# Field rows in DRAM kept eightfold, and one 128-partition transfer per step

**Trace summary.** How to read it: one execution, slowest core, us unless ns; L and a number is a source line. 1 busy time by engine, 2 the same in 40 slices (tenths; PEclk the granted TensorE clock), 3 DMA queues, 4 the chain that set the end, 5 groups by cost and what they waited for, 6 DMA issues and landing times.

```text
span 852.6 us, 8821 instructions
## 1 busy us (share of the span) xinstructions
PE 789.4 (93%) x2546; PEld 443.2 (52%) x2546; DVE 627.0 (74%) x512; ACT 356.5 (42%) x539; POOL 512.4 (60%) x400
## 2 busy tenths in 40 slices
PE   1038999999999999999999999999999999999997
PEld 1025555555555555555555555555655556555554
DVE  3026788877587788887887787877887878876674
ACT  0025444444544434444544444554544445444421
POOL 6767705776677756877567767777567773333210
PEclk9999999999999999999999999999999999999999
DMA  6009999999899998999999999999989988999992
GB/s 195 7 10 225 231 241 244 246 232 216 203 224 233 225 216 200 228 228 226 219 215 228 228 223 208 230 231 218 241 201 230 242 202 208 235 229 209 228 217 49
DMA packets 65805, 177.38 MB, mean 208 GB/s; under 512 B 17422, under 2 KB 22798, under 8 KB 65655
## 3 DMA queue, kind: packets, MB, share of 16 engines
q1 hardware_dynamic: 55799, 174.55, 89.1%
q0 software_dynamic: 9984, 2.58, 2.9%
HBM read 174.43 MB, written 2.63 MB: 208 GB/s over the span
## 4 chain that ended last, share of the span: by engine, by line
PE 82%; POOL 10%; issue 5%; DMA 1%; ACT 1%; DVE 1%; POOLq 0%; DVEq 0%; ACTq 0%
PE psum L756 55%; PE psum L766 9%; POOL rows L424 7%; PE psum L738 6%; PE psum L773 5%; POOL zl L429 2%; PE psum L713 2%; PE psum L731 2%; PE psum L789 2%; PE psum L721 1%; DMA rows<-tbl_dram,ids_now 1%; PE psum L781 1%; PE psum L685 0%; ACT zh L611 0%; ACT squares L610 0%
## 5 line engine op out<-in xcount | busy, mean ns | idle before, releaser
L756 PE MATMUL psum<-products,w 128*128 128x512 f32 x1216 | 552.6, 593 | 2.1 <-DVE products L496 2.1
L496 DVE TENSOR_TENSOR products<-products,psum 128x1024 f32<-128x1024 f32 x320 | 379.6, 1218 | 62.9 <-DMA products<-x_dram 56.9
L424 POOL DMA_INDIRECT rows<-tbl_dram,ids_now x312 | 311.2, 997 | 121.1 <-issue 93.6
L756 PEld LDWEIGHTS psum<-products,w 128*128 128x128 f32 x1216 | 230.6, 190 | 229.5 <-issue 201.2
L429 POOL TENSOR_TENSOR zl<-squares,zh 128x1024 fp32r<-128x1024 f32 x84 | 201.0, 2394 | 178.6 <-ACT zh L611 173.8
L610 ACT ACTIVATE squares<-psum 128x1024 f32<-128x1024 f32 (+1 forms) x128 | 117.3, 917 | 86.9 <-PE psum L738 86.5
L611 ACT ACTIVATE zh<-psum 128x1024 fp32r<-128x1024 f32 (+1 forms) x128 | 117.1, 915 | 0.0
L738 PE MATMUL psum<-xsel,sel 104*128 104x512 f32 (+1 forms) x224 | 111.5, 568 | 1.9 <-DVE xsel L486 1.9
L513 DVE TENSOR_TENSOR zh<-products,zh 64x512 fp32r<-64x512 f32 x32 | 67.2, 2098 | 60.3 <-ACT zh L617 60.0
L635 ACT ACTIVATE maps<-psum 128x512 f32<-128x512 f32 x32 | 19.1, 597 | 179.7 <-PE psum L756 169.4
L766 PE MATMUL psum<-zh,w0h 128*128 128x512 f32 x192 | 81.8, 426 | 0.2 <-ACT zh L611 0.2
(11 more groups left out here) (48 smaller groups left out, 338.0 us busy)
## 6 DMA issues: line engine op xcount, KB each, us to landing
products<-x_dram SPq DMA_DIRECT2D x640, 256.0 KB, 7.4
rows<-tbl_dram,ids_now POOLq DMA_INDIRECT x312
x_dram<-xrows SPq DMA_DIRECT2D x32, 80.0 KB
w<-w_dram SPq DMA_DIRECT2D x1, 1280.0 KB, 9.3
top<-top_dram SPq DMA_DIRECT2D x2, 512.0 KB, 10.5
squares<-w0a_dram SPq DMA_DIRECT2D x1, 448.0 KB, 3.2
products<-w0b_dram SPq DMA_DIRECT2D x1, 448.0 KB, 4.1
maps<-sel_dram SPq DMA_DIRECT2D x1, 364.0 KB
```

Of the source, the lines that this page charges most:

```text
L424: pool.indirect_dma_start(rows[:, f * DIM:(f + 1) * DIM], None, tables[f], bass.IndirectOffsetOnAxis(ap=ids_now[:, f:f + 1], axis=0)).then ...
L496: dve.tensor_tensor(to, to, hid[:, tile % 2:tile % 2 + 1, :].to_broadcast([P, PAIR, COLS]), ALU.mult).then_inc(multiplied, 1)
L756: ins = pe.matmul(acc[tile % 2], w1[:, c + n, :], products[:, prod(e), n * COLS:(n + 1) * COLS], start=(opens(e) and n == 0), stop=(closes ...
```

**Starting point.**

| what | before |
|---|---|
| time, median of 3 runs | 854.89 us (854.66 to 855.26) |
| the profiled execution: time, span | 854.4 us, 852.6 us |
| TensorE busy | 789.4 us, 93% of the span |
| VectorE busy | 627.0 us, 74% |
| ScalarE busy | 356.5 us, 42% |
| GpSimd busy | 512.4 us, 60% |
| DMA moved | 177.38 MB, mean 208 GB/s |
| granted TensorE clock, mean | 0.998 |

**Reference program.**

```python
e  = stack of 39 table rows per sample      # x0: (1024, 39, 16), tables gathered by ids
z0 = einsum('bid,bjd->bdij', x0, x0)        # all pairs of fields
cur0 = relu(einsum('bdk,kl->bld', z0, W0))  # 128 maps
next_h, direct0 = split(cur0, 2, axis=1)    # 64 maps each
z1 = einsum('bid,bjd->bdij', x0, next_h)    # 39 fields x 64 maps, for each dim and sample
cur1 = relu(einsum('bdk,kl->bld', z1, W1))
z = sum(concatenate([direct0, cur1], 1), -1)
h = relu(concatenate([z, dense_ctx], 1) @ W_top1 + b_top1)
y = relu(h @ W_top2 + b_top2) @ W_top3
```

**Modification.** Every field row is written to DRAM eight times, by two transfers a tile (even rows, odd rows). The layout in DRAM is by pairs of neighbouring fields, so a step takes four neighbouring fields: two for partitions 0 to 63, two for partitions 64 to 127. One transfer fills all 128 partitions of a step: its source has sixteen rows of 4 KB (two pairs by eight copies), each for eight neighbouring partitions. The second store of a tile also waits for the store of the tile before it, in place of a wait in the last step's spread. SyncE comes to the store one event earlier (STORE_LAG). The rows of W1 and the repeated field follow the new order; TensorE, VectorE and ScalarE do the same operations as before.

```diff
@@ -40,9 +40,16 @@
 PART = DIM - DT
 
 
+
 CH1 = -(-FIELDS // 2)
+STEPS1 = CH1 // PAIR
 FPAD = 2 * CH1
 HALF = CH1 - 1
+LAST = FPAD - 3
+
+
+ENGINES = 16
+COPIES = ENGINES // 2
 
 
 LOW_AT = 64
@@ -74,7 +81,7 @@
 LOW_LEAD = 1
 LOW_LAG = 2
 SPREAD_LEAD = 6
-STORE_LAG = 0
+STORE_LAG = -1
 RELU_LAG = 3
 SUM_LAG = RELU_LAG + 3
 
@@ -274,7 +281,7 @@
         b1 = sb("b1", [P, TOP1 // P])
         b2 = sb("b2", [P, TOP2 // P])
         y_row = sb("y_row", [1, P + BATCH])
-        x_dram = nc.dram_tensor("x_dram", (RING, 2, CH1, COLS), F32, kind="Internal").ap()
+        x_dram = nc.dram_tensor("x_dram", (RING, 2 * STEPS1, COPIES, PAIR, COLS), F32, kind="Internal").ap()
 
         stage_sel = maps[:].rearrange("p a d b -> p (a d b)")[0:KR, 0:CH0 * P]
         stage_w0a = squares[:].rearrange("p a c -> p (a c)")[:, 0:CH0 * MAPS]
@@ -369,21 +376,22 @@
                 was = user_before(e, "steps1", NPROD)
                 if was is not None:
                     wait_read(sp, was, i)
-                if opens(e) and tile == 0:
-                    sp.wait_ge(x_stored[0], 16)
-                for h in range(2):
-                    if h and closes(e) and tile + 1 < TILES:
-
-                        sp.wait_ge(x_stored[(tile + 1) % RING], 16 * ((tile + 1) // RING + 1) + i * 16)
-                    src = x_dram[tile % RING, h, c:c + PAIR, :]
-                    sp.dma_start(products[h * NEXT:h * NEXT + NEXT, prod(e), :].rearrange("p (n c) -> p n c", n=PAIR),
-                                 src.partition_broadcast(NEXT)).then_inc(spread[prod(e)], 16)
+                if opens(e) and tile in (0, TILES - 1):
+                    sp.wait_ge(x_stored[tile % RING], 32 * (tile // RING + 1))
+                src = x_dram[tile % RING, c:c + 2].rearrange("h r n c -> (h r) (n c)")
+                src = bass.AP(src.tensor, src.offset, [src.ap[0], (0, P // ENGINES), src.ap[1]])
+                sp.dma_start(products[:, prod(e), :], src).then_inc(spread[prod(e)], 16)
 
             def store_x(e, i):
                 tile = events[e][1]
                 sp.wait_ge(copied, through("copies", e, i))
-                sp.dma_start(x_dram[tile % RING].rearrange("h n c -> (h n) c"),
-                             xrows[:, tile % XRING, :]).then_inc(x_stored[tile % RING], 16)
+                for n in range(PAIR):
+                    if n and tile >= 2:
+
+                        sp.wait_ge(x_stored[(tile - 1) % RING], 32 * ((tile - 1) // RING + 1) + i * 32)
+                    src = xrows[n:FPAD:PAIR, tile % XRING, :]
+                    src = bass.AP(src.tensor, src.offset, [src.ap[0], (0, COPIES), src.ap[1]])
+                    sp.dma_start(x_dram[tile % RING, :, :, n, :], src).then_inc(x_stored[tile % RING], 16)
 
             def load_dense(b, i):
                 src = dense_in[b] if isinstance(i, int) else dense_in[bass.ds(b + i, 1)].rearrange("a d n -> (a d) n")
@@ -477,7 +485,7 @@
                     flat = ids_all[:].rearrange("p b f -> p (b f)")
                     dve.tensor_copy(ids_now[:], flat[:, at:at + FIELDS] if isinstance(i, int) else
                                     flat[:, bass.ds(at, FIELDS)])
-                dve.tensor_copy(rows_kept[:, :, FIELDS:FPAD], rows_df[:, :, HALF:HALF + 1])
+                dve.tensor_copy(rows_kept[:, :, FIELDS:FPAD], rows_df[:, :, LAST:LAST + 1])
                 dve.tensor_copy(rows_kept[:, :, 0:FIELDS], rows_df).then_inc(laid_out, 1)
 
             def split_x(e, i):
@@ -491,7 +499,7 @@
                 if opens(e):
                     dve.wait_ge(hid_ready, tile + 1 + i * QUARTERS)
                 uses = sum(k in LAYER1 and prod(x) == prod(e) for x, (k, _, _) in enumerate(events[:e + 1]))
-                dve.wait_ge(spread[prod(e)], 32 * uses + i * (32 * a_block["steps1"] // NPROD))
+                dve.wait_ge(spread[prod(e)], 16 * uses + i * (16 * a_block["steps1"] // NPROD))
                 to = products[:, prod(e), :].rearrange("p (a b) -> p a b", a=PAIR)
                 dve.tensor_tensor(to, to, hid[:, tile % 2:tile % 2 + 1, :].to_broadcast([P, PAIR, COLS]),
                                   ALU.mult).then_inc(multiplied, 1)
@@ -595,7 +603,7 @@
                 act.copy(xsel[0:FPAD, tile % XSEL, :], slot_of(e)[0:FPAD, 0, :])
                 if tile >= XRING:
                     n = (tile - XRING) // RING + 1
-                    act.wait_ge(x_stored[(tile - XRING) % RING], 16 * n + i * 16)
+                    act.wait_ge(x_stored[(tile - XRING) % RING], 32 * n + i * 32)
                 act.copy(xrows[:, tile % XRING, :], slot_of(e)[0:FPAD, 0, :]).then_inc(copied, 1)
 
             def square(e, i):
@@ -833,8 +841,10 @@
     w0 = np.asarray(inputs["L0_rec_W0"])
     w1 = np.asarray(inputs["L0_rec_W1"])
     a, b = weight_rows()
-    w1_at = (np.arange(CH1)[None, :] + CH1 * (np.arange(P)[:, None] // NEXT)) * NEXT + np.arange(P)[:, None] % NEXT
-    w1_at[NEXT:, HALF] = w1_at[:NEXT, HALF]
+    c, half = np.arange(CH1)[None, :], np.arange(P)[:, None] // NEXT
+    field = c // PAIR * 2 * PAIR + half * PAIR + c % PAIR
+    field[field >= FIELDS] = LAST
+    w1_at = field * NEXT + np.arange(P)[:, None] % NEXT
     t1 = np.asarray(inputs["W_top1"])
     top1 = np.zeros((P, 2, TOP1), t1.dtype)
     top1[:, 0] = t1[NEXT:NEXT + MAPS]
```

**Outcome.** Change in run time: +6.0%.

The changed kernel takes 905.42 us (median of 4 runs, 904.0 to 909.86), against 854.78 us before on the same chip: a ratio of 1.0604, 95% interval 1.0571 to 1.0637. It is slower by 50.6 us. Times are medians of the fast runs; a run over 1.5% above the fastest of its kernel is left out. The profiled execution took 909.86 us, with a span of 908.0 us and a mean granted clock of 0.996.

The account below looks back on a forecast made before the run. It took TensorE to bound the kernel from about 57 us on. Some 5 us won in all and 1 to 3 in tile 0, less about 1 for the longer store, made some 6 us: 849 us, range 842 to 866.

Parts of the forecast that it names:

- TensorE bounds the kernel: From about 57 us on TensorE sets the time, busy throughout from 260 to 760 us but not always at its best rate.
- The first spread behind the store lands 7.8 us after it: At a tile's store (426.19 us), the next tile's first spread lands at 434 us; TensorE needs it near 436.
- these 6.8 us: From about 427 us, the next tile's first spread takes 2.2 + 1.8 + 2.8 us (the last is latency).
- the 2.8 us of latency: Last term in the sum for the first spread behind the store, added to 427 + 2.2 + 1.8 to give 434 us.
- A margin of 2 us: At the store, the next tile's first spread is there at 434 us and TensorE needs it near 436.
- Spreads get faster: In each step, sixteen different DRAM rows instead of two shared ones cut a spread from 2.3 to 1.8 us.
- TensorE would win some 5 us in the loop and 1 to 3 in the first tile: TensorE's lost rate comes back: about 2.1 us in 160 to 260 us, less later; 1 to 3 us in tile 0.
- short stalls: TensorE's 320 instructions in 160 to 260 us against 327 in 660 to 760 us, read as short hidden stalls.
- It ends slower if full DMA engines cannot take 17.9 MB more: If same-row reads did not hold spreads: 80 us more transfers, a third or so exposed, about 880 us; chance of slower 0.27.

**Why the prediction was wrong.**

The main cause of the 50.6 us: the store that SyncE issues once a tile, eight times as large and one event earlier in its queue, stands in front of the first spread of the tile that TensorE comes to next (a spread is the transfer that brings a step's field rows), and that spread comes too late for TensorE: in 24 of 32 tiles TensorE starts within 0.15 us of the product being ready, in the kernel before in one. The store put back by one event alone, with all eight copies, took 867.2 us instead of 905.4; the store cut to one copy from the fifth tile on, alone, took 869.8; both together, from the first tile on, took 858.1, against 855.2 for the kernel before on that chip. Each edit alone restores TensorE's rate over 260 to 760 us (1615 and 1625 instructions; the changed kernel did 1515, the kernel before 1619). So the loss in the loop needs both, and is not a sum of two costs.

1. *TensorE bounds the kernel.* True of the kernel before; after the change it no longer held. After the change the chain that ended last is 54% TensorE and 24% DMA; before it was 82% and 1%.

2. *The first spread behind the store lands 7.8 us after it (426.2 to 434), TensorE needs it near 436, so it fits, narrowly.* This is the step that failed. VectorE could start on it only 9.2 us after the store was issued (456.50 to 465.67). The spread was issued 1.8 us after the store, where the forecast had allowed 0.8: the two stores took SyncE 1.66 us to issue, the one before 0.28. From the spread's issue to its use were 7.4 us, not 6.8. Of the three terms in these 6.8 us, the 2.8 us of latency stand in no row; with one copy stored, a spread was used 5.0 us after its issue, where 1.8 for the transfer and 2.8 make 4.6, so these two were not far off. And the sum left out that VectorE must multiply the step, 1.22 us, before TensorE has it: 10.4 us, against the 10 us that the forecast's own two times left (426.2 to 436). A margin of 2 us was a miss of about half a us in this tile, and then the steps behind it came 2.0 to 2.5 us apart while TensorE needs one in 1.7 us, so that the stall grew. (A small misreading beside it: SyncE's last issue before the old store began at 418.08 and ended at 419.16.) The first and last stores in SyncE's queue lie 782 us apart after (58.1 to 840.9, less 0.8 for the second half of the last one) and 731 us before (56.5 to 787.5): 51 us in 31 intervals, on average 1.65 us a tile.

3. *Spreads get faster, 1.8 us a step instead of 2.3, since each engine has its own row.* The size was wrong, and the direction is not shown for the rows alone. With the same big stores, put back by one event, shared rows in two transfers took 879.9 us, and own rows (sixteen source rows, each for eight partitions) in one transfer 867.2 us; the two differ in the number of transfers too. Where the store was small, no difference showed: 222 GB/s with own rows and 223 with shared ones, both at a share of 0.99, with TensorE at the same rate. In the changed kernel, steps that queue behind each other came 2.0 to 2.5 us apart. The estimate took the rate from the loads at the start, 140 GB/s at a share of 0.49, and scaled it to a full share; no run here moved such bytes at 286 GB/s.

4. *TensorE would win some 5 us in the loop and 1 to 3 in the first tile.* It won nothing, because nothing was lost there. The forecast read 320 instructions in one stretch of 100 us and 327 in another as short stalls. But from the ninth tile to the thirteenth, first matmul of the second layer to first matmul, TensorE took 97.35 us in the kernel before (264.96 to 362.31) and 97.32 us with own rows, a small store and the old place (268.73 to 366.05), and the four tiles after them as long. In 160 to 260 us only one tile was slow, 26.7 us instead of 25.0, and there VectorE waited 8.8 us for gathered table rows, not for field rows. VectorE's waits for field rows, 56.9 us before and 77.0 us with own rows and a small store, did not set TensorE's rate. At the start the larger stores cost 3.5 us: from the laying out of the first rows to the first product are 20.0 us after and 16.4 us before.

5. *It ends slower if full DMA engines cannot take 17.9 MB more, about 880 us.* The right side with the wrong mechanism. With the store put back by one event the engines took those bytes at 244 GB/s, and that kernel needs 867.2 us. In the changed kernel they moved 231 GB/s at a share of 0.93 over 260 to 760 us, with a hole at the store (0.42 in 456 to 460 us).

What stays open: why the last 2.8 us remain between the kernel with both edits (858.1) and the kernel before (its trace is 0.8 us later at the first rows, and 2.4 us slower in the seventh tile, where the granted clock was 0.79 in 230 to 238 us instead of 1.00); whether own rows or single transfers save time where the big store is carried; and how much a store carried by all sixteen engines would have spared, which was not tried.

**What to carry to other kernels.**

A transfer that feeds the bounding engine must be timed from the moment the queue ahead of it can move, through every transfer in front of it and every engine behind it, to the moment of use; here 640 KB and 1.4 us more of issuing ahead of a spread, with 1.22 us of VectorE behind it, turned a small slack into a loss of 1.65 us a tile. Before growing a transfer, look what follows it in its queue, and let the urgent one go first: the same bytes cost 38 us less one place later. A high DMA share with an unbothered TensorE promises nothing from faster reads. And before a lower count of instructions in some stretch is taken for a loss, compare the times of the same instruction one period apart: here four tiles took 97.3 us with and without the supposed stalls.

**What the runs showed of the hardware.**

- **A full share is not a full rate.** With own rows, a small store and the old place, the kernel moved 222 GB/s over 260 to 760 us at a DMA share of 0.99; with the same spreads and the big store, it moved 244 GB/s at 0.97. The share did not show how much more the engines could move.
- **A transfer may use fewer than sixteen engines.** Spreads whose source had only two rows outermost, each for 64 partitions, ran SyncE's queue at a share of 0.142 and the kernel to 3402.65 us; on the kernel before, the same form gave 0.130 and 3332.85 us. The changed kernel's store, 20 rows, ran at 0.68 to 0.69, with 200 to 203 GB/s, both without spreads at 60 us and in the loop. The Trainium skill, "DMA: Bandwidth & Descriptors", section "Why a DMA increments its semaphore by 16 and not by 1", says that the number of engines is the largest one up to 16 that divides the slowest dimension of both sides, which makes 2 for two rows and 10 for 20 rows. The traces agree, with 0.142 and 0.130 against 2/16 = 0.125 and 0.68 against 10/16 = 0.625; the first two include the stores, the last whatever GpSimd's gathers moved meanwhile.
- **One transfer or two halves.** The Trainium skill, "DMA: Bandwidth & Descriptors", section "Rules for kernel authors", advises one transfer over 128 partitions in place of two to disjoint halves, as these share the same engines. No run here tried that alone with all sixteen engines; with own rows and a small store, single transfers took 858.1 us and did not beat the halves of the kernel before (855.2), which TensorE bounds.
- **The form of a store sets its time on SyncE.** Each of the two stores of every second row took about 0.75 us to issue, with 320 KB (median 0.784) and with 40 KB (0.744) alike; the plain store of 40 rows took 0.279.
